# Batch 1 embedded 10 steps ahead, the last tokens routed in two halves, and TensorE turning the identity into an unread bank

**Profile.** One profiled execution on the slowest core, in us unless ns is written; L12 is line 12 of the kernel. 1 busy time (PEld: TensorE's weight loads), 2 busy tenths in 40 slices (PEclk: granted clock), 3 DMA queues, 4 the chain that ended last, 5 costly groups with the idle time before them and its releaser, 6 DMA issues. The chain is left out here.

```text
span 667.0 us, 11429 instructions
## 1 busy us (share of the span) xinstructions
PE 566.8 (85%) x3881; PEld 397.1 (60%) x3881; DVE 394.2 (59%) x1124; ACT 324.1 (49%) x584; POOL 164.0 (25%) x216
## 2 busy tenths in 40 slices
PE   6896689789999999999889888404999999999991
PEld 5784445236654666556334433403988988989991
DVE  5332756766767677775776730321677677777731
ACT  4352135656658566676565654202444544444350
POOL 0542221001213251221500140650032132033033
PEclk9896658999999899998999969755999999999996
DMA  5757456534403482024760000046065375372222
GB/s 177 182 181 230 93 169 211 149 65 112 111 11 120 119 244 53 2 81 143 204 175 17 18 32 3 31 153 205 2 158 170 67 183 156 58 194 25 48 32 32
DMA packets 49535, 73.69 MB, mean 110 GB/s; under 512 B 6072, under 2 KB 31379, under 8 KB 49488
## 3 DMA queue, kind: packets, MB, share of 16 engines
q1 hardware_dynamic: 41136, 64.54, 32.4%
q0 software_dynamic: 6288, 7.77, 6.9%
q10 hardware_dynamic: 2064, 0.77, 0.5%
HBM read 45.58 MB, written 27.92 MB: 110 GB/s over the span
## 5 line engine op out<-in xcount | busy, mean ns | idle before, releaser
L916 DVE CUSTOM_DVE_ANT_0 masked<-bank,rel 128x512 bf16<-128x512 f32 x256 | 166.4, 688 | 107.4 <-PE bank L621 95.2
L819 ACT ACTIVATE probs<-bank 128x512 f32<-128x512 f32 x256 | 138.8, 594 | 94.9 <-PE bank L639 94.3
L621 PE MATMUL bank<-stacks 54*128 54x512 f32 x256 | 67.6, 527 | 27.4 <-DVE top_score L916 21.4
L1341 POOL DMA_INDIRECT out_dram<-given,taken x32 | 50.7, 1585 | 162.4 <-DVE given L1287 155.1
L1234 ACT ACTIVATE act_raw<-bank,b1T 128x512 f32<-128x512 f32 x64 | 43.8, 689 | 78.5 <-PE bank L178 55.2
L1274 DVE TENSOR_TENSOR hidden<-act_raw,hidden 128x512 fp32r<-128x512 f32 x64 | 44.2, 692 | 58.9 <-ACT hidden L1242 58.9
L666 PE MATMUL bank<-probs,v_aug 128*32 128x512 f32 x512 | 70.6, 626 | 0.1
L621 PEld LDWEIGHTS bank<-stacks 54*128 54x128 f32 x256 | 25.3, 195 | 75.1 <-DVE top_score L916 47.6
L639 PE MATMUL bank<-stacks 56*128 56x512 f32 x256 | 64.9, 495 | 0.0
L635 PE MATMUL bank<-rel_fold,ident_fold 64*128 64x128 bf16 x512 | 42.1, 229 | 6.8 <-ACT probs L819 6.7
L1073 POOL DMA_INDIRECT slots<-rows,slot_at x32 | 31.7, 991 | 41.1 <-DVE slot_at L1001 32.5
(11 more groups left out here) (171 smaller groups left out, 1226.4 us busy)
## 6 DMA issues: line engine op xcount, KB each, us to landing
parts<-qk_part SPq DMA_DIRECT2D x48, 256.0 KB, 3.1
stacks<-parts SPq DMA_DIRECT2D x64, 192.0 KB, 4.8
x_tiles_in<-in_x_dram SPq DMA_DIRECT2D x16, 512.0 KB, 4.0
w_raw_even<-in_L_ffn_W_dram SPq DMA_DIRECT2D x6, 1024.0 KB, 7.4
x_tiles_in<-in_L_ffn_W_dram SPq DMA_DIRECT2D x5, 1024.0 KB, 4.9
h_and_ln<-in_L_ffn_W_dram SPq DMA_DIRECT2D x5, 1024.0 KB, 7.9
slots<-rows SPq DMA_DIRECT2D x8, 520.0 KB, 5.1
taken<-slots SPq DMA_DIRECT2D x8, 520.0 KB, 3.8
```

The costliest lines, as they stand in the source:

```text
L621: pe.matmul(max_bank(b, n)[side][:, :], q_stack[deep, g, pair, t * P:(t + 1) * P], k_stack[deep, g, pair, :], start=True, stop=True).then_ ...
L819: act.activation(probs[n // GH % 2][:, hd, n % 2, :], psP[i][:, :], ACT.Exp, scale=slope[g * GH + hd]).then_inc(p_done.sem, 1)
L916: dve.tensor_tensor_reduce(masked[side][:, :], max_bank(b, n)[side][:, :], rel[:, first:first + T], 1.0, LOWEST, ALU.add, ALU.max, top_sco ...
L1341: pool.indirect_dma_start(out=out[:, :], out_offset=bass.IndirectOffsetOnAxis(ap=taken[i][:, s, TOKEN:TOKEN + 1].bitcast(U32), axis=0), in ...
```

**Old kernel.**

| what | us |
|---|---|
| median of 3 runs (lowest to highest) | 670.33 (669.36 to 671.69) |
| the profiled execution, and its span | 668.76, 667.0 |
| 34 to 50 us: TensorE busy, granted clock | 15.24 of 16, 1.00 |
| 84 to 100 us | 13.49 of 16, 0.50 |
| 417 to 434 us | 8.36 of 17, 0.70 |
| 434 to 450 us | 0.53 of 16, 0.50 |
| 450 to 458 us | 0.41 of 8, 0.50 |
| 458 to 467 us | 7.10 of 9, 0.62 |
| 500 to 650 us | 148.37 of 150, 1.00 |

**Computes.**

```python
h = einsum('bhid,oi,od->bho', x, weighted_sum, weight)      # x: 4 x 512 x 256 x 4, h: 4 x 512 x 256
h = h + attn(layernorm(h))       # 16 heads of 16, ALiBi bias, softmax over 512 tokens, projection
# mixture of experts on xf = layernorm(h), N = 2048 rows:
logits = xf @ Wr + br            # 8 experts
topv, topi = top_k(logits, 2);  gates = softmax(topv)
rank = cumsum(sel) - sel         # place of a token in its expert's list; kept if below cap = 512
hid = gelu(xg @ W1[e] + b1[e])   # 256 -> 1024 -> 256 for the 512 rows of each expert
out = h + scatter_add(gate * (hid @ W2[e] + b2[e]))
```

**Change tried.** Batch 1 is moved ahead by 10 steps and not 16, and is embedded in bank 4 (`psO`) instead of two banks of the scores. All four x tiles of batch 0 are loaded at the start, two of them into space that the probabilities take later. VectorE makes the low part of batch 0's q and k instead of GpSimd, and batch 0's value products stand three steps earlier on the grid. In the last batch, tokens 0 to 255 and 256 to 511 are turned, routed, ranked and scattered one half after the other. The first expert's weights get places of their own (the embedding's weights and turned tiles, no longer in use), are split in eight pieces by ScalarE (high) and GpSimd (low) during the last batch's attention and not after it, and the second expert's weights are loaded right behind that. At the end of the first Block TensorE turns the identity 110 times into bank 7, at the start of the second 30 times; nothing reads these results.

```diff
-EARLY = (0, 16, 0, 0)
+EARLY = (0, 10, 0, 0)
...
-        put(products, 2 * n - 12, "value", n)
-        put(second, 2 * n - 11, "value_out", n)
+        put(products, 2 * n - 12, "next value", n)
+        put(second, 2 * n - 11, "next value_out", n)
+        put(products, 2 * n - 15, "first value", n)
+        put(second, 2 * n - 14, "first value_out", n)
...
+    for k in range(KH):
+        put(second, 2 * k + 5, "last weights_high", k)
+        put(second, 2 * k + 6, "last weights_low", k)
...
+                        (51, "other rank", 0), (47, "last turn_half", 0), (48, "last route", 0),
+                        (49, "last turn_half", 1), (50, "last route", 1), (51, "last rank", 0),
+                        (52, "last rank", 1)):
...
+                        (49, "other rows_copy", 1), (52, "other gap", 0), (48, "last copy_half", 0),
+                        (49, "last row_norm", 2), (49, "last row_norm", 3), (50, "last copy_half", 1),
+                        (52, "last gap", 0), (53, "last gap", 1)):
...
+                        (53, "scatter", 0), (54, "scatter", 1), (55, "other scatter", 2), (56, "other scatter", 3),
+                        (50, "last logits", 0), (51, "last choose", 0), (52, "last gates", 0),
+                        (52, "last place", 0), (53, "last logits", 1), (54, "last choose", 1),
+                        (55, "last gates", 1), (55, "last place", 1), (56, "last scatter", 2),
+                        (57, "last scatter", 3)):
...
+
+KEPT_ON = (110, 30)
...
         quarter = stacks.rearrange("p w g h t -> p (w g h t)").rearrange("p (q n) -> p q n", q=4)
-        w1_first = [quarter[:, i, :].rearrange("p (c n) -> p c n", c=CH) for i in range(2)]
-        w2_first = [quarter[:, 2 + i, :].rearrange("p (k n) -> p k n", n=C) for i in range(2)]
+        w1_second = [quarter[:, i, :].rearrange("p (c n) -> p c n", c=CH) for i in range(2)]
+        w2_second = [quarter[:, 2 + i, :].rearrange("p (k n) -> p k n", n=C) for i in range(2)]
+        wtok = [sb(f"wtok{i}", [P, XD, CH, C], F32R) for i in range(2)]
+        turned_parts = sb("turned_parts", [P, 4, XD * CH * P], F32R)
+        w1_first = [wtok[i].rearrange("p d c n -> p (d c n)").rearrange("p (c n) -> p c n", c=CH) for i in range(2)]
+        w2_first = [turned_parts[:, 2 * i:2 * i + 2, :].rearrange("p i n -> p (i n)")
...
+        def piece(w1_at, w2_at, k):
+
+            if k < KH // 2:
+                return w1_at[:, k // 2, k % 2 * CAP:(k % 2 + 1) * CAP]
+            at = 2 * (k - KH // 2)
+            return w2_at[:, at:at + 2, :]
 
...
+        x_start = [early[:, i * 1024 + 4096:(i + 1) * 1024 + 4096] for i in range(2)]
...
 
+        def x_tile(b, t):
+
+            return x_start[t - 2] if b == 0 and t > 1 else x_tiles_in[:, t % 2, :]
...
         def embed_bank(b, t):
 
-            return psP[t % 2] if b == 1 else y_bank(b, t)
+            return psO if b == 1 else y_bank(b, t)
 
         def y_bank(b, n):
 
-            return psO if b == 0 and n % 2 else psY
+            return psP[1] if b == 0 and n % 2 else psY
 
         def spare(b):
...
 
+        def keep_clock(pe, count):
+
+            for _ in range(count):
+                pe.transpose(bank[7][:, 0:P], ident[:, :], ident[:, :])
+
...
                 def load_x(b, t):
-                    if b < NB:
-
+                    if b == 1 and t < 2:
+                        sp.wait_ge(xt_full.sem, xt_full.at(0, 2 * t + 1))
+                    elif b:
                         sp.wait_ge(xt_full.sem, xt_full.at(b, 2 * t - 3))
-                        sp.dma_start(x_tile[t % 2], x_tiles[b * NT + t]).then_inc(x_loaded[t % 2].sem, 16)
-
-                load_x(0, 0)
-                load_x(0, 1)
-                load_x(0, 2)
+                    sp.dma_start(x_tile(b, t), x_tiles[b * NT + t]).then_inc(x_loaded[t].sem, 16)
+
+                for t in range(NT):
+                    load_x(0, t)
                 with nc.allow_non_contiguous_dma("biases by partition"):
...
+                        if b == 0 and n in (1, 3):
+                            load_x(1, n // 2)
+                        elif b and b + n // 4 < NB:
                             load_x(b + n // 4, (n // 2 + 2) % NT)
...
+                    elif what == "weights_low" and n == KH - 1:
+                        sp.wait_ge(w_split.sem, w_split.at(0, 0))
+                        load_weights(sp, 0, 1, w1_raw, w2_raw)
                     elif what == "scores" and (b, n) == (NB - 1, 0):
...
                         if (b, n) == (0, 5):
-                            pe.wait_ge(h_copied.sem, h_copied.at(1, NT - 1))
+                            pe.wait_ge(v_done.sem, v_done.at(0, 1))
...
+                                pe.wait_ge(h_copied.sem, h_copied.at(1, NT - 1))
                         for hd in range(GH):
...
+                    elif what == "turn_half":
+                        pe.wait_ge(row_ready.sem, row_ready.at(b, 2 * n + 1))
+                        if n == 0:
+                            pe.wait_ge(p_done.sem, p_done.at(b, 2 * NU - 1))
+                        for c in range(CH):
+                            for t in (2 * n, 2 * n + 1):
+                                at = (c * 2 + t % 2) * P
+                                last = pe.transpose(psP[n][:, at:at + P], rows[:, t, c * P:(c + 1) * P],
+                                                    ident[:, :])
+                        last.then_inc(r_turned.sem, 1)
                     elif what == "route":
-                        pe.wait_ge(r_out.sem, r_out.at(b, CH - 1))
...
+                keep_clock(pe, KEPT_ON[0])
...
+                    elif what == "copy_half":
+                        act.wait_ge(r_turned.sem, r_turned.at(b, n))
+                        act.activation(rowsT[:, :, 2 * n * P:2 * (n + 1) * P],
+                                       psP[n].rearrange("p (c n) -> p c n", c=CH), ACT.Copy).then_inc(r_out.sem, 1)
+                    elif what == "weights_high":
+                        act.wait_ge(w_loaded[0].sem, w_loaded[0].at(0, 0))
+                        act.wait_ge(v_done.sem, v_done.at(b, 1))
+                        act.activation(piece(w1_first[0], w2_first[0], n), piece(w1_raw, w2_raw, n),
+                                       ACT.Copy).then_inc(first_high, 1)
                     elif what == "gap":
...
+                    elif what == "qk_low" and b == 0:
+                        dve.wait_ge(qk_done.sem, qk_done.at(b, n))
+                        dve.tensor_tensor(qk_part[1][:, n % 2, :], qk_raw[:, n % 2, :],
+                                          qk_part[0][:, n % 2, :], ALU.subtract).then_inc(low_ready.sem, 1)
...
-                    elif what == "qk_low":
+                    elif what == "qk_low" and b:
...
+                    elif what == "weights_low":
+                        pool.wait_ge(first_high, n + 1)
+                        last = pool.tensor_tensor(piece(w1_first[1], w2_first[1], n), piece(w1_raw, w2_raw, n),
+                                                  piece(w1_first[0], w2_first[0], n), ALU.subtract)
+                        if n == KH - 1:
+                            last.then_inc(w_split.sem, 1)
...
-                        pool.wait_ge(slot_ready.sem, slot_ready.at(b, 0))
-                        for i, t in ((n // 2, n % 2 * 2), (n // 2, n % 2 * 2 + 1)):
+                        pool.wait_ge(slot_ready.sem, seen(slot_ready, b, n // 2))
+                        i, first = (n % 2, n // 2 * 2) if b == NB - 1 else (n // 2, n % 2 * 2)
+                        for t in (first, first + 1):
...
-                    if (what, n, b) == ("rows_copy", 0, NB - 1):
-                        pool.wait_ge(first_high, 1)
-                        pool.tensor_tensor(w1_first[1], w1_raw, w1_first[0], ALU.subtract)
-                        pool.tensor_tensor(w2_first[1], w2_raw, w2_first[0], ALU.subtract).then_inc(w_split.sem, 1)
...
+                keep_clock(pe, KEPT_ON[1])
```

More of the change, by code:

```diff
@@ L144, in timeline @@
-    for at, what, n in ((42, "sum", 0), (43, "sum", 1), (43, "moments", 0), (44, "moments", 1), (43, "norm", 0),
-                        (44, "norm", 1), (50, "logits", 0), (51, "choose", 0), (52, "gates", 0), (52, "place", 0),
-                        (53, "scatter", 0), (54, "scatter", 1), (55, "scatter", 2), (56, "scatter", 3)):
+    for at, what, n in ((39, "other turn_y", 0), (39, "turn_y", 1), (41, "project", 0), (42, "project", 1),
+                        (47, "other turn_rows", 0), (48, "other turn_rows", 1), (49, "other route", 0),
+                        (51, "other rank", 0), (47, "last turn_half", 0), (48, "last route", 0),
+                        (49, "last turn_half", 1), (50, "last route", 1), (51, "last rank", 0),
+                        (52, "last rank", 1)):
+        put(products, at, what, n)
@@ new lines, in timeline @@
+    for at, what, n in ((42, "sum", 0), (43, "other sum", 1), (43, "moments", 0), (44, "moments", 1),
```

(118 more changed lines are left out.)

98 lines of the change are left out of this document (36 added, 62 removed).

**Forecast.** It saw TensorE idle at the first stacks (5.75 us) and before the experts (21.20 us): 670.3 - 5 (first stage) - 7 (seam) + 1 (ScalarE) = 659 us, said as 658 us for a better clock; range 651 to 665 us.

**Outcome.** Change in run time: -1.4%.

The changed kernel took 659.91 us (median of 4 runs, 659.12 to 661.6), against 669.85 us for the kernel before beside it (668.12 to 671.69): ratio 0.9855, 95% interval 0.982 to 0.9889. The profiled executions, 668.76 and 660.6 us, have spans of 667.0 and 658.8 us, 8.2 us apart.

A forecast was written before the change was run, and what follows sets the result against it.

The forecast's parts named there:

- the first stage: Start of the kernel, up to the seam: mostly moved embedding, a little from VectorE's low parts; -5 us.
- the seam to the experts: From routing the last tokens to the experts' first products: earlier scatters and a full-clock start of the experts, -7 us.
- 1 us for ScalarE: Batch 3's attention: ScalarE splits the first expert's weights there in eight copies, which may cost 1 us.
- 1 us more for the clock: Around 84 us: a better filled TensorE may get a higher clock than 0.50, so 658 and not 659 us.
- The seam, two halves: Last batch's scatters: the first four start 5 us earlier, and the last scatter ends about 5 us earlier.
- The turns of the identity: Experts' start at full clock: about 1 us of the 1.97 us row turning and 2 us of the first products.
- The overrun of the turns: End of the first Block: the 110 turns, up to 27 us, could eat some of the 5 us; counted -4 us.
- three half tiles of embedding: Before batch 0's last qk product: 3 x 1.92 = 5.8 us move between the max matmuls; most of it expected to stay.
- the low parts on VectorE: First stage: VectorE taking batch 0's low parts brings a little, within the -5 us.

The follow-up runs named there:

- the first experiments: Four runs: changed kernel with last tokens in one part, without turns, batch 1 at 16 steps, and that with turns before max matmuls: 665.84, 655.16, 656.07, 667.39 us.

**Why the total was right and the first stage's reason wrong.**

**The total.** 658 us were forecast, in 651 to 665 us, and 659.91 us measured, against 669.85 us before. The main cause is two gains of about the same size: the last tokens in two halves (about 5 us; with them put back in one part, the ratio to the kernel before was 0.9934 and not 0.9855), and batch 0's value products three steps earlier (about 4 us when made alone, about 6 us when taken out of the change). The forecast had two terms, 5 us for the first stage and 7 us for the seam to the experts, less 1 us for ScalarE and with 1 us more for the clock. The seam was near in size, with its parts sized otherwise; the first stage's reason was wrong, and that its size came out is luck, since it was met by a part of the change that had no price.

**The seam, two halves: right.** The forecast put the end of the last scatter about 5 us earlier. From the store of the last sums to the end of the last scatter it was 28.33 us before and 23.00 us after, 5.33 us less. With the last tokens put back into one part, and all else changed, it was 29.44 us; the stages from the sums to the last expert's output took 234.13 us, against 234.36 us before and 229.21 us in the changed kernel, and the time was 665.84 us.

**The turns of the identity: the forecast gave them 3 us, and in the changed kernel they gave 1 us and cost 1.5 us.** The forecast had the experts begin at full clock. TensorE did run the turns at full clock in the end, and the eight turns of the first expert's rows took 1.09 us and not 1.97 us; but after 1.79 us of waiting for the split rows the first products ran at 0.63 us each, the 1.2 GHz level, until about 456.9 us, and 0.40 us after that. In exchange the 110 turns, 14.71 us long, held the end of the first Block: rows were loaded 6.33 us after the last scatter, and 4.82 us after it without any turns. Without them the stages behind the sums took 228.70 us, 0.51 us less than with them, and the time, 655.16 us with a ratio of 0.9784 (0.9715 to 0.9853), is not above the change's. The Trainium skill, page "TensorE: Matmul & The Clock Gate", Part 1, says that the throttled clock is the default and that activity releases it; the profiles agree that activity comes before the higher level, and the changed kernel shows that it did not keep it through the next wait.

That is one outcome of two. Four other kernels have the same 140 turns: the change with the last tokens in one part, with batch 1 at 16 steps, with batch 1 at 16 steps and turns ahead of the first max matmuls, and with the value products late. In all four the first products, after the same wait of 1.79 us, took 0.39 to 0.40 us from the second on. From the end of the last scatter to the last expert's output it was 203.60 to 205.18 us in these four, 206.21 us in the changed kernel, and 205.70 to 206.03 us in the three kernels without turns. So the turns can help, by 2.4 us at most in these profiles, of which their hold of the Block (0 to 1.85 us) is already taken off. Why the changed kernel's profile shows the lower clock is not known.

**The overrun of the turns: foreseen, its size near.** The forecast took 1 us off for the turns ending after the last scatter; it was 1.5 us.

**The first stage: the step that failed is that the wait for the first stacks starts from the last qk product, so that three half tiles of embedding moved from before it would save 5.8 us.** The order of the DMA queue of the kernel before shows that it does not: the stacks of the first head group are loaded ahead of the third store.

```profile
44.37 1.30 SPq L479 DMA_DIRECT2D parts<-qk_part  x3
...
47.47 1.32 SPq L479 DMA_DIRECT2D parts<-qk_part  x3
51.60 1.75 SPq L490 DMA_DIRECT2D stacks<-parts  x4
53.40 1.41 SPq L479 DMA_DIRECT2D parts<-qk_part  x3
```

The load waits for the second store, and so for the second qk product. In the changed kernel the last qk product even started 1.99 us later (53.28 for 51.29 us), and the first max matmul still came 0.95 us earlier, not 5 us. The qk products before:

```profile
44.36 0.40 PE L178 MATMUL bank<-lnT,wqkv 128*128 128x512 f32 x1
...
51.29 0.40 PE L178 MATMUL bank<-lnT,wqkv 128*128 128x512 f32 x1
```

Nor did the second qk product gain what was moved away from before it. The products of four half tiles, about 1.5 us each (43.19 - 41.66 us), no longer stand there, yet it ended at 43.8 us after the change and at about 44.6 us before. In their place TensorE stood idle, 7.37 us in all between 21 and 44 us for 3.35 us before, and the first two qk products ran at 0.63 us for each matmul, the 1.2 GHz level, where before they took 0.40 us. And the 10 steps brought nothing later: with batch 1 put back to 16 steps ahead the kernel took 656.07 us (651.13 to 657.88), not more than the change.

**What gained there instead** is a part of the change that the forecast did not price at all: batch 0's value products, three steps earlier. Half of them then ran while TensorE waited for the first stacks. It stood idle there for 5.75 us before, 2.84 us with this move alone, and 1.38 us in the changed kernel, where the first max matmul also came 1.67 us earlier than with the move alone; with everything but this move changed it was 5.59 us. The other half came behind the first max matmul and took 0.28 us each, after the first, in both kernels with the move, for 0.41 us each before, from 63.19 us on (with batch 1 at 16 steps, where the wait was 3.60 us, it was 0.41 us too). Put alone into the kernel before, the move gave a ratio of 0.9938 (0.9863 to 1.0012) and brought the first turning of batch 2's x, a fixed place in TensorE's work, from 144.00 to 138.76 us; the changed kernel without it had a ratio of 0.9945 (0.9887 to 1.0002) and came to that point at 143.59 us, and with it at 139.06 us.

By which way it gains is not settled. Put alone, it took 4.37 us off TensorE's busy time up to that point, for the same number of matmuls, and 0.87 us off its idle time; put into the rest of the change, 0.96 us and 3.57 us. The granted clock between 50 and 117 us was 0.67 before, 0.77 with the move alone, 0.80 with all but the move and 0.85 in the changed kernel, so it does not follow the move alone. The forecast had allowed a better clock 1 us; from the kernel before to the changed one, busy time fell by 3.80 of the 4.94 us at that point.

**The x tiles loaded at once** brought no time that can be seen in the changed kernel: with everything but the value products changed, that point came at 143.59 us, 0.41 us earlier than before. Some of what was won on the x tiles was lost again on ScalarE and GpSimd: two DMA issues of ScalarE took 2.41 and 2.63 us, and TensorE then waited 2.95 us for the low part of a turned x tile and 2.91 us for the last layer norm. But with batch 1 at 16 steps and all else changed that point came at 134.69 us, 4.07 us before that of the kernel with the value products alone. So the x tiles, the low parts on VectorE and the order of the embedding behind the qk and value products may gain, and the 10 steps may take it back; no run here puts either alone into the kernel before.

**ScalarE's eight weight copies**, priced at 1 us, stay open: from the third batch's sums to the fourth's it took 55.17 to 59.43 us in the six kernels that have them (56.37 us in the changed one), and 55.83 and 56.47 us in the two that do not.

**Still open** is how much of the first stage is the clock's chance. The same first stage ended at 413.66 and at 417.24 us in two profiles, which is nearly as much as the gain of the value products, and in the run without turns it came to the first turning of batch 2's x only at 142.11 us. A test of the clock alone, with turns inside the first wait, was not made: in the run that tried it they stood behind the wait and put 8.10 us on the path.

**What to carry to other kernels.**

Where a serial chain (turn, route, rank, scatter) ends in a queue that is busy for a third of its length, do it in two halves and let the second queue behind the first: here 18.30 us from the store of the last sums to the first scatter became 13.00 us. Before moving work away from a wait, find in the queue's own timeline which producer the wait hangs on; and look for work that can run inside the wait: here half of the value products did, and the idle time there fell from 5.75 to 2.84 us. Dummy work that shares a Block with the transfer that it covers must end before that transfer, or it becomes the wait, as the 110 turns did here for 1.5 us.

**What the runs showed of the hardware.**

The granted clock differs between executions of the same code, and the time with it: of the 19 runs of the kernel before beside the first experiments, one took 662.92 us at a mean clock of 0.927 and one 672.31 us at 0.903. The Trainium skill, page "TensorE: Matmul & The Clock Gate", Part 1, calls the cold phase run-variable; these runs agree, with 9.4 us between two runs of one kernel.

Two of ScalarE's DMA issues are slow in all six kernels that load the four x tiles at the start: 2.31 to 2.65 us each, and 0.40 and 0.49 us in the two kernels that do not. The loads queued on SyncE may be the reason; that is not shown. In the changed kernel:

```profile
19.80 2.41 ACTq L846 DMA_DIRECT2D wr<-in_L_ffn_Wr_dram  x1
22.24 2.63 ACTq L846 DMA_DIRECT2D wproj<-in_L_attn_W_proj_dram  x1
```

A scatter that has ended on GpSimd is not yet a Block that has ended: from the end of the last one to the load of the rows it was 4.82 to 4.88 us in every kernel whose turns did not hold it, whichever way the tokens were split.
